# A routed feed-forward stage: scattering a list of row numbers in place of the rows, and one program part for three phases

### Which function is being tuned?

```python
z = layernorm(h)                                    # 32 x 257 tokens, 256 channels
shared = silu(z @ shared_w1.T) * (z @ shared_w2.T) @ shared_w3.T       # hidden 1024
scores = sigmoid(z @ router_w.T)
_, top_idx = top_k(scores + expert_bias, 2)         # two experts of eight for each token
gates = scores * one_hot(top_idx).sum(-2)
h12 = einsum('td,ehd->teh', z, w12)                 # per expert, hidden 256
h1, h2 = split(h12, 2)
routed = einsum('teh,edh->td', silu(h1) * h2 * gates[:, :, None], w3)
out = h + shared + routed
```

### Which lines change?

- Blocks 0 to 8 of phase 1 route up to three further blocks each (before: blocks 0 to 10, two each), so the sorting starts two blocks earlier.
- GpSimd scatters 8 bytes for each token and choice into a list `lst` (130 indirect transfers): where the result goes, and which row of z to read. The list is loaded into SBUF in one transfer.
- Phase 2 gathers each tile of 128 rows from `zd` by that list (136 indirect transfers) and scatters its 128 results into `yd` at the places of their tokens (136 more). Phase 3 then loads a block's results with one plain transfer of 512 KB; a block of phase 3 gets its own results added straight into `acc`.
- All three phases are one program part without a loop; each engine goes from block 21 to tile 0 and from tile 135 to block 22 by semaphores. ScalarE's queue starts the loads of h and the stores of `acc`, which SP's queue did before.

```diff
+    TP = P
+    NQ = NT
+    ROWS = K * P * LT
-    X1 = K // 3
-    XN = 2 * X1
+    X1 = 9
+    XN = 22
     NX = 3
-    zs = nc.dram_tensor("zs", [(NT + NE) * P, D], F32, kind="Internal").ap()
-    ys = nc.dram_tensor("ys", [NT * P, D], F32, kind="Internal").ap()
+    yd = nc.dram_tensor("yd", [ROWS * TOP + NQ * P, D], F32, kind="Internal").ap()
+    lst = nc.dram_tensor("lst", [P * NQ, 2], I32, kind="Internal").ap()
+    NG = 2 * NX
+    NY = 4
...
+            def load_y(c):
+                if c >= XN and c > XN:
+                    sp.wait_ge(own_ok, c - XN)
+                elif 2 <= c < XN:
+                    sp.wait_ge(cb_ok, c - 1)
+                q = slot_of(c)
+                rows, wide = (P, GOT) if c < B else (B, TOP * D)
+                src = yd[c * P * LT * TOP:(c * P + rows) * LT * TOP, :].rearrange("(p r) d -> p (r d)", p=rows)
+                sp.dma_start(yg[q][0:rows, 0:wide], src[:, 0:wide]).then_inc(y_in[q], 16)
+            def load_c(c):
+                if c >= NX:
+                    sp.wait_ge(out_d[c % NX], 16 * (held[c % NX] + c // NX))
+                sp.dma_start(hc[c % NX][:], hscr[c]).then_inc(hc_in[c % NX], 16)
+            def store_c(c):
+                sp.wait_ge(cb_ok, c + 1)
+                sp.dma_start(out[c, 1:N, :].rearrange("(t p) d -> p t d", p=P), hc[c % NX][:]).then_inc(out_d[c % NX], 16)
...
-            for k in range(XN):
-                if k > 0:
-                    store_acc(sp, k - 1)
-                    if k < XN - 1:
-                        load_h(sp, k + 1)
...
-                elif k >= X1 + 3:
-                    per = -(-(K - NX) // (XN - X1 - 3))
-                    for s in range(NX + per * (k - X1 - 3), min(K, NX + per * (k - X1 - 2))):
-                        load_s(s)
-            store_acc(sp, XN - 1)
...
+            sp.wait_ge(l_out, 16)
+            sp.wait_ge(ix_out, 16 * T * TOP)
+            sp.dma_start(itab[:].rearrange("p q x -> p (q x)"), lst.rearrange("(p q) x -> p (q x)", p=P)).then_inc(l_out, 16)
+            sp.wait_ge(xt_ps, NT)
             sp.wait_ge(acc_out, 16 * XN)
+            for c in range(NX):
+                load_c(c)
+            for p in range(NY):
+                sp.wait_ge(ys_out[p], 16 * (NT // NY))
+            for c in range(XN):
+                load_y(c)
+                if c % PAIRS == PAIRS - 1:
+                    load_y(XN + c // PAIRS)
+                store_c(c)
+                if c + NX < XN:
+                    load_c(c + NX)
...
         @block.tensor
+            pe.wait_ge(unit_ok, 1)
+            unit_of = lambda i: pe.value_load(units[0:1, i:i + 1], min_val=NS, max_val=NU - 1)
+            unit = {0: unit_of(0)}
+            tile_turn(pe, 0)
+            for i in range(NT):
+                if i < NT - 1:
+                    unit[i + 1] = unit_of(i + 1)
+                    tile_turn(pe, i + 1)
+                else:
+                    turn(pe, XN)
+                if i >= 2:
+                    tile_output(pe, i - 2, unit.pop(i - 2))
+                if i >= 1:
+                    tile_back(pe, i - 1)
+                tile_hidden(pe, i, unit[i])
+                if i == 0:
+                    output(pe, XN - 1, NS - 1)
...
         @block.scalar
+                    if u == 1 and k > 0:
+                        store_acc(act, k - 1)
+                        load_h(act, k + 1)
...
         @block.vector
-                if (k, u) == (X1 + 3, 2):
+                if (k, u) == (X1 + 2, 2):
                     slots(0)
                     slots(1)
...
             for k in range(XN, K):
                 for u in range(NS):
                     product(dve, k, u)
                     split(dve, k, u)
                     if u == 0 and k > XN:
                         total(dve, k - 1)
+                        combine(k - 1)
                     if k < K - 1:
                         if u == 1:
                             z_norm(dve, k + 1)
                         if u == 2:
                             z_low(dve, k + 1)
-                    if u >= 1 and u - 1 < len(combined(k)):
-                        combine(combined(k)[u - 1])
+                    if u in (1, 2):
+                        combine(PAIRS * (k - XN) + u - 1)
...
         @block.gpsimd
+            def gather(i):
+                if i >= NG:
+                    pool.wait_ge(xt_ps, i - NG + 1)
+                pool.indirect_dma_start(zg(i), None, zd_rows,
+                                        bass.IndirectOffsetOnAxis(itab[:, i, 1:2], 0)).then_inc(zg_in[i % NG], 16)
+            def scatter(i):
+                pool.wait_ge(y_ok, i + 1)
+                pool.indirect_dma_start(yd, bass.IndirectOffsetOnAxis(itab[:, i, 0:1], 0),
+                                        ysb[i % NY], None).then_inc(ys_out[i % NY], 16)
...
+            for c in range(TOP):
+                pool.wait_ge(idx_ok, c + 1)
+                for n in range(T):
+                    rows = P if n < B * LT else B
+                    pool.indirect_dma_start(lst, bass.IndirectOffsetOnAxis(adrs[0:rows, n, c:c + 1], 0),
+                                            codes[0:rows, n, c, :], None).then_inc(ix_out, 16)
+            pool.wait_ge(l_out, 32)
...
+            for i in range(NG):
+                gather(i)
+            for i in range(NT):
+                if i >= 1 and i + NG - 1 < NT:
+                    gather(i + NG - 1)
+                scatter(i)
```

More of the change, by code:

```diff
@@ L1096, in stage_b @@
     zx = z3[1:]
+    NG = 2 * NX
+    NY = 4
+    zg = lambda i: zx[i % NG // 2][:, i % 2, :]
+    ysb = [raws[:, p * D:(p + 1) * D] for p in range(NY)]
     zhi = [sb("zhi%d" % p, [P, FT, L], F32R) for p in range(2)]
@@ L1108, in stage_b @@
     top = sb("top", [P, T])
-    idxs = sb("idxs", [P, T, TOP], I32)
+    adrs = sb("adrs", [P, T, TOP], I32)
+    quot, adrf = (raws[:, 5 * WIDE + n * T:5 * WIDE + (n + 1) * T] for n in range(2))
     gates = sb("gates", [P, T, TOP])
@@ L1114, in stage_b @@
     first8 = sb("first8", [P, NE])
[L1115 to L1119, removed]
     units = sb("units", [1, NT], I32)
-    turns = sb("turns", [1, NT], I32)
-    te, tp, tq = (raws[0:1, 4 * WIDE + n * NT:4 * WIDE + (n + 1) * NT] for n in range(3))
-    mark = sb("mark", [P, K + 1])
+    te = raws[0:1, 4 * WIDE:4 * WIDE + NT]
     by_tile = lambda t: t.rearrange("p (t e) -> p t e", e=NE)
@@ L1139, in stage_b, with half @@
         sem(x) for x in ("hid_ps", "sil_ok", "uu_ok", "hhi_ok", "hlo_ok", "out_ps", "acc_ok"))
-    rt_step, mask_ok, pos_ps, pos_ok, idx_ok, tail_ok = (
-        sem(x) for x in ("rt_step", "hits_ok", "pos_ps", "pos_ok", "idx_ok", "tail_ok"))
+    rt_step, mask_ok, pos_ps, pos_ok, idx_ok = (
+        sem(x) for x in ("rt_step", "hits_ok", "pos_ps", "pos_ok", "idx_ok"))
     consts = [(rwr[:], a["routerT"]), (ebias[:], a["ebias"]), (pref[:], a["pref"]), (rowid[:], a["rowid"]),
-              (tileid[:], a["tileid"]), (spare[:], a["spare"])]
+              (tileid[:], a["tileid"]),
+              (codes[:].rearrange("p t c x -> p (t c x)"), a["codes"]), (itab[:].rearrange("p q x -> p (q x)"), a["slots"])]
     EXTRA = K - X1
     held = [len(range(p, EXTRA, NX)) for p in range(NX)]
+    def half(j):
+        return j // NX % 2 if j % NX == 2 else 1 - j // NX % 2
     def norm(dve, k, h, z, done):
@@ L1172, in turn, with hidden @@
         last.then_inc(t_ps, 1)
-    def hidden(pe, k, u):
+    def hidden(pe, k, u, halves=(0, 1)):
         p = k % 2
@@ L1183, in hidden @@
             pe.wait_ge(uu_ok, k * NS + u - 1)
-        for c in range(2):
+        for c in halves:
+            if k == XN and u == 0:
+                pe.wait_ge(xu_ok, NT - 1 + c)
+            if k == XN and u == 1:
+                pe.wait_ge(xhl_ok, NT - 1 + c)
             for m in range(2):
@@ L1198, in output @@
             pe.wait_ge(acc_ok, k)
+        if u == 0 and k == XN:
+            pe.wait_ge(y_ok, NT)
         for t in range(LT):
@@ L1211, in silu @@
             act.wait_ge(uu_ok, k * NS + u - 1)
+        if k == XN and u < 2:
+            act.wait_ge(xu_ok, NT)
         act.activation(sil[:, u % 2, :].rearrange("p (c l) -> p c l", c=2),
@@ L1218, in head @@
             act.wait_ge(out_ps, k * NS + u - 1)
+        if k == XN and u < 2:
+            act.wait_ge(xy_ps, NT)
         act.activation(hhi[:, u % 2, :], uu[:, u % 2, :], ACT.Copy).then_inc(hhi_ok, 1)
@@ L1238, in product @@
         dve.wait_ge(sil_ok, k * NS + u + 1)
+        if k == XN and u < 2:
+            dve.wait_ge(xh_ps, NT)
+            dve.wait_ge(xhh_ok, NT)
         dve.tensor_tensor(uu[:, u % 2, :].rearrange("p (c l) -> p c l", c=2),
@@ L1245, in split, with tile_turn @@
         dve.tensor_tensor(hlo[:, u % 2, :], uu[:, u % 2, :], hhi[:, u % 2, :], ALU.subtract).then_inc(hlo_ok, 1)
+    def tile_turn(pe, i):
+        pe.wait_ge(zg_in[i % NG], 16 * (i // NG + 1))
+        if i == 0:
+            pe.wait_ge(lo_ok3, XN)
+            pe.wait_ge(pos_ok, 1)
+        if i == 1:
+            pe.wait_ge(th_ok, 2)
```

(284 more changed lines are left out.)

411 lines of the change are left out of this document (66 added, 345 removed).

### What did one profiled run look like?

One profiled execution on the slowest core, in us unless ns is written; L12 is line 12 of the kernel. 1 busy time (PEld: TensorE's weight loads), 2 busy tenths in 40 slices (PEclk: granted clock), 3 DMA queues, 4 the chain that ended last, 5 costly groups with the idle time before them and its releaser, 6 DMA issues. The chain is left out here.

```text
span 2556.5 us, 44029 instructions
## 1 busy us (share of the span) xinstructions
PE 2258.6 (88%) x15379; PEld 1854.2 (73%) x15380; DVE 1363.2 (53%) x2864; ACT 1005.3 (39%) x2072; POOL 716.2 (28%) x804
## 2 busy tenths in 40 slices
PE   3789999999999999999885999996869999998988
PEld 2567767767767767767653999996857777777887
DVE  5356666666666666666631444473324334344655
ACT  0134454444444444454542333321224444442222
POOL 3332332332332332332102111027740000003665
PEclk9689999999999999999975999998979999999999
DMA  2244143233234243243213233115532222223565
GB/s 74 35 67 70 49 73 70 48 75 70 48 76 70 47 76 70 46 77 61 47 31 116 107 124 108 63 51 173 173 116 85 86 86 86 85 85 116 179 185 160
DMA packets 153298, 221.11 MB, mean 86 GB/s; under 512 B 26290, under 2 KB 97860, under 8 KB 153140
## 3 DMA queue, kind: packets, MB, share of 16 engines
q1 hardware_dynamic: 140340, 184.19, 28.3%
q0 software_dynamic: 12800, 34.75, 4.3%
HBM read 95.16 MB, written 71.14 MB: 65 GB/s over the span
## 5 line engine op out<-in xcount | busy, mean ns | idle before, releaser
L791 DVE TENSOR_REDUCE mx<-ps 128x2 f32<-128x514 f32 x512 | 350.8, 685 | 214.3 <-PE ps L447 214.0
L631 ACT ACTIVATE pT<-ps 128x514 f32<-128x514 f32 x512 | 307.6, 601 | 378.6 <-PE ps L464 375.0
L447 PE MATMUL ps<-km,q 112*128 112x258 f32 x1024 | 264.2, 340 | 90.4 <-DVE mx L791 78.3
L447 PEld LDWEIGHTS ps<-km,q 112*128 112x128 f32 x1024 | 162.9, 191 | 187.3 <-DVE mx L791 139.8
L464 PE MATMUL ps<-q,km 114*128 114x258 f32 x1024 | 234.7, 312 | 12.4 <-ACT pT L631 9.4
L1189 PE MATMUL ps<-zhi,whi 128*128 128x256 f32 x1056 | 220.3, 291 | 3.9 <-DVE zlo L1227 1.5
L1189 PE MATMUL ps<-zhi,wlo 128*128 128x256 f32 x1056 | 214.7, 285 | 0.0
L1189 PE MATMUL ps<-zlo,whi 128*128 128x256 f32 x1056 | 213.4, 284 | 0.0
L464 PEld LDWEIGHTS ps<-q,km 114*128 114x128 f32 x1024 | 165.6, 196 | 61.8 <-issue 31.5
L1026 POOL TENSOR_TENSOR rs<-rs,mhalf 128x2 f32<-128x2 f32 x32 | 22.2, 695 | 547.0 <-DVE mv L823 547.0
L1212 ACT ACTIVATE sil<-ps 128x512 f32<-128x512 f32 x132 | 78.9, 597 | 239.1 <-PE ps L1189 238.3
(11 more groups left out here) (320 smaller groups left out, 4928.6 us busy)
## 6 DMA issues: line engine op xcount, KB each, us to landing
z<-zs SPq DMA_DIRECT2D x136, 128.0 KB, 2.0
ys<-z SPq DMA_DIRECT2D x136, 128.0 KB, 1.7
q<-qhi SPq DMA_DIRECT2D x128, 129.0 KB, 4.3
km<-khi SPq DMA_DIRECT2D x256, 64.5 KB, 3.2
xs<-in_x SPq DMA_DIRECT2D x64, 256.0 KB, 4.4
raws<-in_wu SPq DMA_DIRECT2D x12, 768.0 KB, 5.3
hscr<-h SPq DMA_DIRECT2D x34, 256.0 KB, 5.1
hb<-hscr SPq DMA_DIRECT2D x33, 256.0 KB, 3.7
```

Of the source, the lines that this page charges most:

```text
L447: last = pe.matmul(ps[:, k, 0:NP], q2[p % U][0:MAXROW, QAT[g], t * P:(t + 1) * P], km[p % 2][0:MAXROW, k, g, :], start=True, stop=True)
L631: act.activation(pT[:, 2 * g:2 * g + 2, t, :], ps[:, 4:6, 0:N], ACT.Exp, scale=HD ** -0.5).then_inc(s_ok, 1)
L791: dve.tensor_reduce(mx[:, t, 2 * QAT[g]:2 * QAT[g] + 2], ps[:, 0:2, 0:N], AX_X, ALU.max, negate=True).then_inc(mx_ok, 1)
```

### How long did it take before?

| | |
|---|---|
| time, median of 3 runs (lowest to highest) | 2562.62 us (2558.36 to 2564.83) |
| time of the profiled execution | 2558.27 us |
| its span | 2556.5 us |
| busy share of the span: PE, DVE, ACT, POOL | 88%, 53%, 39%, 28% |
| scatter of rows to `zs`, x130 | 131.0 us busy on POOL, 1008 ns each |
| gather of rows from `ys`, x130 | 132.9 us busy on POOL, 1023 ns each |
| issue to landing, median: store of 256 KB to `hscr`, load of 256 KB to `hb` | 5.1 us, 3.7 us |

### What did the forecast say?

The prediction took TensorE to bound all three phases. Its terms, 50 us in phase 1, 29 in phase 2 and 15 in phase 3, sum to 94 us off, giving 2469 us, between 2425 and 2515 us.

### Faster or slower?

New time over old: 0.9794, so faster.

| | before | after |
|---|---|---|
| time, median | 2564.42 us (2558.36 to 2567.11, 10 runs) | 2511.34 us (2501.87 to 2524.97, 9 runs) |
| ratio, 95% interval | | 0.9794, 0.9773 to 0.9816 |
| profiled execution, its span | 2558.27 us, 2556.5 us | 2506.55 us, 2504.7 us |
| start of the span to the first transposes of tile 0 | 1898.3 us | 1852.3 us |
| tile 0 to tile 135 | 413.3 us | 378.5 us |

The change is faster by 53 us. Of the spans' difference of 51.8 us, the first tile comes 46.0 us earlier, the tiles take 34.8 us less, and what follows the last tile takes 29.0 us more. The last three lines go by the starts of the first and the last transposes of a tile, from the listing of that source line in each trace.

A forecast was written before the change was run, and what follows sets the result against it.

The forecast's parts named there:

- Phase 1, forecast 50 us: Late phase 1: taking loads of h off SP's queue and the row scatter out of the phase gives 50 us back.
- It fits: Phase 1: 130 small scatters need 135 us, within the 179 us of 10.4 blocks left after slots.
- Phase 2, forecast 29 us: Phase 2: without the loop all 136 tiles take 2.85 us, not a mean of 3.06, giving 29 us; GpSimd's transfers stay hidden.
- Phase 3, forecast 15 us back: Phase 3: plain loads replace gathers, but SP's one-block-at-a-time queue and VectorE's second combine limit the gain to 15 us.
- The way to end slower: Phase 2: GpSimd's indirect transfers at 1.9 us each make tiles 3.8 us, total about 2600 us; chance of slower overall 0.05.

### Why was the prediction right in its direction and range, and wrong in its parts?

The main cause of the 53 us gain is that the sort is done three blocks earlier, which brings the first tile 46.0 us forward; the loop taken out of phase 2 gives 34.8 us, and a new order of transfers in phase 3 takes 29.0 us back. With the sort alone put three blocks later the changed kernel took 2564.1 us, 1.0007 of before (0.9986 to 1.0027). With the loops alone written out in the kernel before, it took 2523.3 us, 0.9853. With the loads of results alone moved ahead in phase 3, the changed kernel took 2467.35 us, 0.9624. The forecast of 2469 us, in a range of 2425 to 2515 us, was 42 us too low for the 2511.34 us measured, which lies only 3.7 us inside the upper end.

**Phase 1, forecast 50 us, measured 46 us earlier start of the first tile: size right by luck, reason wrong.** The forecast took TensorE's two waits before the first tile (29.1 us for blocks whose h stood in SP's queue, 17.5 us for the tile itself) as time to be had by moving these loads to another queue and scattering a list in place of rows. They were slack behind GpSimd: when they went, TensorE waited for GpSimd's scatters instead. With the loads alone moved, the kernel before took 2568.24 us against 2561.79 us without the move, so nothing was gained; the wait for the tile grew to 47.2 us. The list is also no shorter for GpSimd than the rows. The 130 indirect scatters of the kernel before, then of the changed one (min/median/max ns, first and last start):

```profile
L1624 POOL DMA_INDIRECT zs<-z,idxs x130: 865/962/1414, 1719.5 to 1891.7; - x130
```
```profile
L1897 POOL DMA_INDIRECT lst<-codes,adrs x130: 862/968/1449, 1669.3 to 1845.0; - x130
```

First to last it is 172.2 us for rows and 175.7 us for the list. The list starts 50.2 us earlier, about three blocks of 17.2 us, and tile 0 comes 46.0 us earlier. Whether the earlier sort would have paid without the move of the loads was not tried.

**"It fits": true by a hair.** The forecast gave the 130 small scatters 135 us, from a window with 48 instructions of GpSimd in 50 us. That count holds other instructions too: the kernel before has a small addition on GpSimd for each block between its scatters. The scatters' own starts give 172.2/129 = 1.33 us each before and 1.36 us after, so the list took 177 us of the 179 us that the forecast had for it between the sort and the end of phase 1. In the trace of the changed kernel the load of the list is issued at 1847.0 us, the first gather starts at 1849.4 us, and tile 0 follows at 1852.3 us with a wait of 2.4 us: GpSimd still sets the end of phase 1, level with TensorE.

**Phase 2, forecast 29 us, measured 34.8 us: right.** The loop cost TensorE 413.3 - 378.5 us over 135 tiles, 0.26 us each, and writing it out alone, in the kernel before, gives the pace of the changed kernel (2.79 against 2.80 us a tile) and 2523.3 us. GpSimd's gather and scatter, 973 and 992 ns busy each, stay under the 2.80 us of a tile. The Trainium skill (Runtime: NRT & Kernel Launch, section Instruction fetch mechanics) says that a taken branch stalls the engine when its target lies outside the window of instructions held at that moment. No run here shows whether the jump back of this loop left that window, and the loop before also decoded four expert numbers from one code; which of the two cost the 0.26 us is open.

**Phase 3, forecast 15 us back, measured 29 us lost: the step that failed.** The forecast saw the chain in SP's queue (combine, store, next load of results) and priced two turns at one block of 17.2 us, so that it would only take most of the gain. In the trace of the changed kernel a block in phase 3 lasts 25.5 us (the second combine of one block, VectorE's adding of results into a finished block, starts at 2328.2 us, that of the next at 2353.8 us). Such a block on TensorE, then its first products after the wait for VectorE's split of the hidden values (`hlo`), and products 3.8 us later:

```profile
2332.20:2357.70 25.50, 19.50 (x149) 19.12 (x149) 12.46 (x25) 5.30 (x9) 0.00 (x0) 0.92 0.39 125
```
```profile
2357.70 0.77 PE L1224 MATMUL ps<-whi,hhi 128*128 128x256 f32 x2 [5.68 <-DVE hlo L1275]
2358.26 0.63 PE L1224 MATMUL ps<-whi,hlo 128*128 128x256 f32 x2
2358.69 0.63 PE L1224 MATMUL ps<-wlo,hhi 128*128 128x256 f32 x2
...
2361.47 0.40 PE L1207 MATMUL ps<-zhi,wlo 128*128 128x256 f32 x2
2361.70 0.39 PE L1207 MATMUL ps<-zlo,whi 128*128 128x256 f32 x2
```

TensorE waits 6.0 us in the block for this split, and pairs of products start 0.43 us apart after the wait, 0.23 us apart later. The granted clock of 0.92 makes about 2 us of the 25.5 us (estimate), and 17.2 + 6.0 + 2 is 25.2. The error was to compare the sum of two turns, of some 9 us each, with a block. The two combines lie one unit of the block apart, a quarter of 17.2 us or 4.3 us, and the turn between them takes 10.2 us (2343.61 to 2353.77): 1.8 us of combining, 2.2 us for the store to land, 0.4 us to issue the load of h, 5.8 us for two loads of 512 KB; VectorE's next split stands behind the second combine. With the results loaded ahead, the stretch from the last tile to the end fell from 273.9 to 225.2 us. The Trainium skill (DMA: Bandwidth & Descriptors, section Anatomy of one DMA — SWDGE (gpsimd) path) says that DMA engines do not wait on semaphores, and that the issuing sequencer waits before it dispatches. The trace of SP's queue agrees with it: the load of results, whose buffer is free, is issued at 2347.97 us, behind the load of h that waited for the store.

**The way to end slower**, GpSimd at 1.9 us per indirect transfer in phase 2, did not come: a tile's two transfers took 1.97 us of GpSimd's time together.

### What carries over to other kernels?

When an engine waits at the end of a phase, ask what releases the phase, and take off the time of that chain: here 46.6 us of waits on TensorE were slack behind 130 scatters on GpSimd, and when one of them was taken away the other grew by at least as much. A queue that runs in program order should issue first what waits for nothing; a prefetch that stands behind a store's landing is no prefetch. Compare one turn of a chain with the time between the two uses that it joins, not the sum of its turns with a whole block: here 10.2 us stood where a unit of 4.3 us had room. Count the pace of a transfer by its own starts, not by an engine's instruction count.

### What did the runs show of the hardware that was not expected?

- An indirect scatter of up to 128 rows of 8 bytes cost GpSimd as much as one of up to 128 rows of 1 KB: median 968 against 962 ns busy, and 1.36 against 1.33 us from start to start. Between these two sizes the bytes did not set the price.
- Where TensorE had 20 waits of up to 5.7 us in phase 3, the granted clock was 0.87 on average from 2400 us to the end. After a wait of 5.7 us it was 0.50 (1.2 GHz) from 2358 to 2360 us, and 1.00 (2.4 GHz) again from 2361 us. With the results loaded ahead it was 1.00 in the same phase. Of the 48.7 us between the two, 29.6 us are waits of TensorE, and 19.1 us are its longer busy time for the same 1673 matmuls, at a clock of 0.91 against 1.00.
